# Alternating 128-column matmuls with wide ones in an attention block on one core

## The diff under test

The scores of query tile 0 (128 columns) move from the second bank to the third, where tile 1 lies; the clips of VectorE change with it from 512, 512 and 256 columns to 512, 384 and 384. All three banks are claimed before the first matmul of the scores. The three passes of tile 0 are issued one by one behind the three passes of tile 2 (384 columns). In the sum over the values the three passes of key tile 3 (128 columns) are issued one by one behind those of key tile 0 (512 columns); those of key tiles 1 and 2 follow.

```diff
--- before.py
+++ after.py
@@ -46,13 +46,13 @@
 
 
 AREA = {3: 0, 2: 512, 0: 896, 1: 1024}
-BANKS = [[3], [2, 0], [1]]
-BANK_COLS = [(0, 512), (512, 1024), (1024, 1280)]
+BANKS = [[3], [2], [0, 1]]
+BANK_COLS = [(0, 512), (512, 896), (896, 1280)]
 BLOCK_ORDER = [3, 2, 0, 1]
 WIDTH = {i: P * (i + 1) for i in range(TT)}
 TRI = 1280
 
-BLOCKS_DONE = [1, 3, 4]
+BLOCKS_DONE = [1, 2, 4]
 
 
 PLACES = 13
@@ -744,27 +744,45 @@
                 mm.then_inc(ring_filled, 1)
 
             def scores(g):
+
                 pe.wait_ge(ring_freed, USE["k", g] + 1)
+                banks = [claim(("s", g, n)) for n in range(len(BANKS))]
+                terms = {}
                 for n, blocks in enumerate(BANKS):
-                    bank = claim(("s", g, n))
                     for i in blocks:
                         rows = slice(i * P, (i + 1) * P)
-                        cols = slice(AREA[i] - BANK_COLS[n][0], AREA[i] - BANK_COLS[n][0] + WIDTH[i])
-                        mm = accumulate(bank[:, cols], split_passes(qT[0][:, rows], qT[1][:, rows],
-                                                                    kT[0][:, 0:WIDTH[i]], kT[1][:, 0:WIDTH[i]]))
-                    mm.then_inc(ring_filled, 1)
+                        dst = banks[n][:, AREA[i] - BANK_COLS[n][0]:AREA[i] - BANK_COLS[n][0] + WIDTH[i]]
+                        terms[i] = [(dst, l, r) for l, r in split_passes(qT[0][:, rows], qT[1][:, rows],
+                                                                         kT[0][:, 0:WIDTH[i]], kT[1][:, 0:WIDTH[i]])]
+                for n, (dst, l, r) in enumerate(terms[3]):
+                    mm = pe.matmul(dst, l, r, start=(n == 0), stop=(n == 2))
+                mm.then_inc(ring_filled, 1)
+                for n in range(3):
+                    dst, l, r = terms[2][n]
+                    mm = pe.matmul(dst, l, r, start=(n == 0), stop=(n == 2))
+                    if n == 2:
+                        mm.then_inc(ring_filled, 1)
+                    dst, l, r = terms[0][n]
+                    pe.matmul(dst, l, r, start=(n == 0), stop=(n == 2))
+                for n, (dst, l, r) in enumerate(terms[1]):
+                    mm = pe.matmul(dst, l, r, start=(n == 0), stop=(n == 2))
+                mm.then_inc(ring_filled, 1)
 
             def attend(g):
 
                 pe.wait_ge(pT_hi_ready, g + 1)
                 pe.wait_ge(pT_lo_ready, g + 1)
                 bank = claim(("z", g))
+                terms = []
                 for j in range(TT):
                     at_keys = slice(4 * j, 3 * (TT - 1) + j + 1, 3)
                     vj = [t[:, g // 2 % 2, j, g % 2 * DH:(g % 2 + 1) * DH] for t in v]
-                    for n, (l, r) in enumerate(split_passes(vj[0], vj[1], pT[0][:, at_keys, :], pT[1][:, at_keys, :])):
-                        mm = pe.matmul(bank[:, j * P:S].rearrange("p (a n) -> p a n", n=P), l, r,
-                                       start=(j == 0 and n == 0), stop=(j == TT - 1 and n == 2))
+                    terms.append([(j, l, r) for l, r in split_passes(vj[0], vj[1], pT[0][:, at_keys, :], pT[1][:, at_keys, :])])
+
+                order = [term for pair in zip(terms[0], terms[3]) for term in pair] + terms[1] + terms[2]
+                for n, (j, l, r) in enumerate(order):
+                    mm = pe.matmul(bank[:, j * P:S].rearrange("p (a n) -> p a n", n=P), l, r,
+                                   start=(n == 0), stop=(n == len(order) - 1))
                 mm.then_inc(ring_filled, 1)
 
             def project_out(g):
```

## The program it belongs to

```python
# x: (8, 512, 256); 16 heads of 128
h = layernorm(x) * (1 + ca) + sa
q, k, v = (h @ Wq.T), (h @ Wk.T), (h @ Wv.T)          # each (8, 512, 16, 128)
scores = clip(q @ k.T / sqrt(128), -1024, 1024) + alibi_and_causal_mask
attn = softmax(scores)
x = x + ga * ((attn @ v) @ Wo)
h = layernorm(x) * (1 + cb) + sb
x = x + gb * (sparsify_2to4(silu(h @ w_gate) * (h @ w_up)) @ w_down)
```

## The kernel as it stood

| | before |
|---|---|
| median of 3 runs | 1614.74 us |
| the profiled execution's own time | 1611.21 us |
| its span | 1609.4 us |
| TensorE matmuls busy | 1535.1 us (95%), 8368 |
| TensorE weight loads busy | 1335.9 us (83%), 8368 |
| VectorE busy | 1322.2 us (82%) |
| ScalarE busy | 1130.3 us (70%) |
| GpSimd busy | 970.0 us (60%) |
| mean granted TensorE clock | 0.988 |

### One profiled run, no edit

The page is one execution under the profiler, slowest core; times in us unless marked ns, Lnnn a source line. Parts: engine busy times, 40 slices in busy tenths (PEclk is TensorE's granted clock), DMA queues, the critical chain, the costliest instruction groups (busy, mean ns, idle before and its releaser), DMA issues. The chain is left out here.

```text
span 1609.4 us, 25650 instructions
## 1 busy us (share of the span) xinstructions
PE 1535.1 (95%) x8368; PEld 1335.9 (83%) x8368; DVE 1322.2 (82%) x2801; ACT 1130.3 (70%) x2515; POOL 970.0 (60%) x1227
## 2 busy tenths in 40 slices
PE   5799999999999999999999999999999789999996
PEld 4688888888888888888888888888888667777775
DVE  5788888888888888888888888888888748887876
ACT  4677777777777877777777777777877655545552
POOL 2467666766576667667766776676665724333444
PEclk9899999999999999999999999999999899999998
DMA  6554565545554655455555555555655520111100
GB/s 222 117 86 87 85 122 96 86 86 117 98 90 86 112 89 101 85 115 86 94 110 101 86 86 112 93 99 86 125 88 98 124 92 27 52 41 40 40 14 26
DMA packets 455461, 144.81 MB, mean 90 GB/s; under 512 B 435360, under 2 KB 447648, under 8 KB 455328
## 3 DMA queue, kind: packets, MB, share of 16 engines
q1 hardware_dynamic: 455328, 143.18, 45.7%
HBM read 25.70 MB, written 8.39 MB: 21 GB/s over the span
## 5 line engine op out<-in xcount | busy, mean ns | idle before, releaser
L380 POOL TENSOR_SCALAR probs<-probs,row_inv 128x512 f32<-128x512 f32 (+3 forms) x512 | 265.6, 540 | 406.5 <-DVE row_inv L629 388.5
L386 POOL TENSOR_TENSOR half_lo<-probs,half_hi 128x512 f16<-128x512 f32 (+3 forms) x512 | 497.9, 1004 | 14.7 <-DMA turned_lo<-half_lo 11.8
L478 ACT ACTIVATE probs<-probs,neg_max 128x512 f32<-128x512 f32 (+3 forms) x512 | 284.7, 557 | 268.1 <-DVE neg_max L624 267.5
L624 DVE CUSTOM_DVE_ANT_0 probs<-probs,key_rel 128x512 f32<-128x512 f32 (+3 forms) x512 | 275.8, 557 | 56.3 <-DVE probs L618 1.5
L618 DVE TENSOR_SCALAR probs<-ring 128x512 f32<-128x512 f32 (+1 forms) x384 | 226.9, 591 | 3.7 <-POOL half_lo L386 1.9
L446 ACT CAST half_hi<-probs 128x512 f16<-128x512 f32 (+3 forms) x512 | 207.7, 458 | 5.0 <-POOL probs L380 3.3
L452 ACT ACTIVATE pT_hi<-turned_hi 128x1664 fp32r<-128x1664 f16 x128 | 204.4, 1597 | 4.1 <-DMA turned_hi<-half_hi 4.1
L960 POOL TENSOR_TENSOR kept_lo<-hid,kept_hi 128x512 fp32r<-128x512 f32 x64 | 103.0, 1642 | 165.0 <-ACT kept_hi L1022 165.0
L605 DVE TENSOR_SCALAR pT_lo<-turned_lo 128x1664 fp32r<-128x1664 f16 x128 | 179.2, 1400 | 5.3 <-DMA turned_lo<-half_lo 5.1
L697 PE MATMUL ring<-kT_hi,qT_hi 128*128 128x512 f32 (+3 forms) x512 | 167.3, 327 | 15.4 <-DVE kT_lo L596 15.4
L697 PE MATMUL ring<-kT_lo,qT_hi 128*128 128x512 f32 (+3 forms) x512 | 165.9, 324 | 0.0
(11 more groups left out here) (174 smaller groups left out, 4081.1 us busy)
## 6 DMA issues: line engine op xcount, KB each, us to landing
xin<-x SPq DMA_DIRECT2D x9, 512.0 KB, 4.8
out<-y_out SPq DMA_DIRECT2D x8, 512.0 KB, 2.9
attn_T<-out_T SPq DMA_DIRECT2D x7, 512.0 KB, 4.0
x<-x SPq DMA_DIRECT2D x7, 512.0 KB, 4.0
attn_in<-attn_T SPq DMA_DIRECT2D x7, 512.0 KB, 4.9
turned_hi<-half_hi SPq DMA_TRANSPOSE x128, 3.9
turned_lo<-half_lo SPq DMA_TRANSPOSE x128, 4.3
stage_pT<-wqT SPq DMA_DIRECT2D x2, 512.0 KB, 4.8
```

The costliest lines, as they stand in the source:

```text
L380: pool.tensor_scalar(blk, blk, row_inv[:, n:n + 1], PROB_SCALE, ALU.mult, ALU.mult).then_inc(probs_ready, 1)
L386: pool.tensor_tensor(half[1][:, cols], probs[:, AREA[i]:AREA[i] + WIDTH[i]], half[0][:, cols], ALU.subtract).then_inc(half_lo_ready, 1)
L478: act.activation(blk, blk, ACT.Exp, bias=neg_max[:, i:i + 1], scale=-1.0, accum_out=row_sum[:, n:n + 1]).then_inc(exp_done, 1)
L624: dve.tensor_tensor_reduce(blk, blk, key_rel[:, S - WIDTH[i]:S], -SLOPE[h], 3e38, ALU.add, ALU.min, neg_max[:, i:i + 1]).then_inc(max_read ...
```

## Forecast, written ahead of the run

The prediction took the sum of what TensorE's matmuls occupy to set the attention stage's end. Order, claims and the shifted copies counted 0 us each, the clips the same sum: 1614.7 + 0, so 1614 us, range 1598 to 1619 us.

## On the chip

The kernel now needs 1.2% more time.

The changed kernel takes 1633.92 us (median of 5 runs, 1632.15 to 1637.6) beside 1613.89 us for the kernel before: a ratio of 1.0125, 95% interval 1.0111 to 1.0139. It is slower by 20 us, or 0.157 us in each of the 128 heads.

The account below looks back on a forecast made before the run.

Parts of the forecast that it names:

- the order of matmuls saves nothing: Scores and sum over the values on TensorE: the order moves six gaps of 0.055 us a head, removes none: 0 us.
- The 0 us for claiming three banks at once: Before the scores: the third bank's earlier user, the previous head's z, is freed before the keys the scores await: 0 us.
- the clips' sum: VectorE's clips of the scores: 512, 384 and 384 columns replace 512, 512 and 256, the same sum.
- The step that failed: First tile's maximum, some 0.4 us later, may shift copies of z, q, k; mostly early enough in attention: 0 us.
- The rival that the prediction named: TensorE's loads run further ahead when wide and narrow matmuls alternate, closing all six gaps: 1572 us; chance of faster 0.24.

Follow-up runs that it names:

- z earlier: The whole change, with ScalarE's copy of the high part of z one exponential earlier, ahead of the first tile's, against the kernel before: 1645.83 us, ratio 1.0215.

## Looking back

### Why the prediction was wrong

The prediction was no change, 1614 us, with 1598 to 1619 us as its range; the time was 1633.92 us.

**The main cause.** Moving the first query tile into the last bank puts its row maximum behind VectorE's clip of that bank. Its exponential on ScalarE starts 0.16 us later in each head, the copies of z, q and k and the reciprocals of the row sums follow 0.17 to 0.19 us later, and VectorE, which goes from one head straight into the next, starts the next head 0.16 us later: 128 x 0.16 is the 20 us. The shift was shown from both sides. The kernel before with only that maximum taken later, and no other change, took 1628.94 us (ratio 1.0102); the regrouped banks alone, with TensorE's order as before, took 1629.99 us (1.0120 of the 1.0125). And the whole change, with z copied ahead of the first tile's exponential and the first reciprocal freed from it, took 1605.79 us (0.9960).

**What held: the order of matmuls saves nothing.** The prediction read from the loads that the loader runs one matmul ahead, so that a 128-column matmul occupies 0.11 us whatever stands beside it. After the change pairs of 512 and 128 columns occupy 0.34 us, 0.23 and 0.11; the new order in the sum over the values alone gave a ratio of 0.9999. The 0 us for claiming three banks at once held nearly: TensorE's new order and claims with the old banks gave 1.0029.

**What held: the clips' sum.** 512, 384 and 384 columns cost what 512, 512 and 256 did; VectorE's busy time is 1323.0 us for 1322.2.

**The step that failed.** The prediction saw that "the first tile's maximum comes some 0.4 us later, which may shift the copies of z, q and k", and then counted 0 us. Its reasons were that TensorE was busy 695 of 700 us, and had waited for VectorE's low part of k (kT_lo) only 4 times in that stretch. The shift measured 0.157 us a head, 20 us. Three things were wrong in that step.

First, the size. By the means of heads 20 to 99 the maximum came 0.56 us later, not 0.4 us. Before the change it ended 0.45 us ahead of its exponential on ScalarE, and a waiting exponential starts 0.05 us behind it. So 0.40 us was absorbed there, just the delay that the prediction named, and the 0.16 us beyond it was not.

Second, it took few recorded waits for slack. The waits of up to 0.2 us for pT_hi (ScalarE's copy of the transposed probabilities, which the sum over the values needs) stand in the rows of the weight loader. They do not appear among those of TensorE's matmuls, because the matmul ahead counts as busy until its modelled end. Before the change pT_hi had ended only 0.25 us in the median before its first load, and 0.05 us, the least seen, in 28 of 117 heads.

Third, it took the sum of TensorE's matmuls to set the end, and so the shift as one that is absorbed. But VectorE starts the next head's clips when it is through with this head's low parts, so the delay comes back every head. Over heads 20 to 99 VectorE's round, from one head's first clip to the next head's, had a median of 9.29 us beside TensorE's 9.37 us from scores to scores, which looks like 0.08 us of room. But heads with extra work, such as the statistics of the next batch row, bring the mean of the round to 9.59 us, and TensorE's mean was 9.58 us: the room was used up. Between 100 and 1200 us VectorE waited for TensorE once (0.5 us) and ScalarE four times (1.3 us), so over whole batch rows the round of these two set the pace before the change already. With 0.16 us added its mean is 9.75 us. That the changed kernel with a shorter round (1605.79 us, 0.9960) is faster than the kernel before points the same way. The 0.41 us (median) between the end of k's low part and its use by the scores was no room for a delay that every head adds.

The rival that the prediction named, loads that run further ahead and 1572 us, was not what happened either; the strongest way to be wrong was on another engine.

### What to carry to other kernels

Where two engines hand a head back and forth, compare periods, not waits: take the time from one head's first instruction to the next head's on each engine, over whole batch rows, heads with extra work included, and look which of the engines hardly ever waits for the others. What is added to that round shows in full. When an operation moves later in one engine's order, hold how far it moves (here 0.56 us) against the slack at its first consumer (0.40 us). List all its consumers, because cutting one way (z earlier: 1.0215) can lengthen the other. And a share of 99% busy TensorE does not say that TensorE sets the pace: the same stretch read 692.64 of 700 us busy when the round of VectorE and ScalarE paced it.

### What the runs showed of the hardware

In these traces the weight loader does not use the spare time under wide matmuls. Behind 128-column matmuls loads follow each other 0.11 us apart; while 512 columns stream the next load still starts 0.23 us after the last, with the next matmul, in the old order and in the new. The Trainium skill, "TensorE: Matmul & The Clock Gate", section "LDWEIGHTS (loading the stationary operand)", gives the time of a load as the columns divided by 1.2 in ns, from which 107 ns is an estimate for 128; the 0.11 us between loads behind a 128 agree. That the load, and not the matmul, takes this 0.11 us is inferred, not shown: a load's own row lasts 0.19 us. The Trainium skill, "TensorE: Matmul & The Clock Gate", section "Step-by-step: what each phase is for", says that loads into the background weight buffer are pulled ahead of matmuls in flight; here it is one load and no more.

Waits of TensorE show only in part in its records: the kernel that is 20 us slower shows only 8.7 us more of the loader waiting for kT_lo and pT_hi between 100 and 1200 us. The Trainium skill, "Perfetto Trace Analysis", warns at its head that matmul busy time is a bad measure since matmuls are pipelined; these traces agree, with a busy share of 95% at both 1609.4 and 1632.1 us.

Left open: what the 0.3% comes from that TensorE's new order and claims cost with the old banks, the first bank that is filled later, the claims at once, or the later landing of transposed probabilities in some heads.
